# The first loads of a two-layer graph kernel: x over two queues, the first adjacency unit ahead of small operations, no wait for x

## The edit

The quarters of `x` are divided over two queues: SyncE issues quarters 0 and 2, ScalarE issues 1 and 3, ahead of its five loads of constants. GpSimd issues unit 0 of `adjT` before its memsets and the making of the identity. GpSimd no longer waits for the first quarter of `x`, so units 1 to 15 are issued right behind the identity.

```diff
         @block.sync
         def _(sp):
-            for c in range(C):
+            for c in (0, 2):
                 sp.dma_start(x_sb[:, part(c)], x_d[:, part(c)]).then_inc(s_x[c], 16)
...
         @block.gpsimd
         def _(pool):
...
+            load(0)
             pool.memset(b.eps_sb, EPS).then_inc(s_const, 1)
             pool.memset(b.ones_sb, 1.0).then_inc(s_const, 1)
             pool.memset(b.tiny_sb, 1e-15).then_inc(s_const, 1)
...
             pool.affine_select(out=ident, in_=ident, compare_op=ALU.not_equal, fill=1.0, base=0,
                                pattern=[[-1, P]], channel_multiplier=1).then_inc(s_const, 1)
-            load(0)
-            pool.wait_ge(s_x[0], 16)
             for u in range(1, T):
                 load(u)
...
+            for c in (1, 3):
+                act.dma_start(x_sb[:, part(c)], x_d[:, part(c)]).then_inc(s_x[c], 16)
             for dst, src in ((b.w0_sb, W0), (b.b0_sb, b0), (b.b0c_sb, b0c), (b.war_sb, W1T), (b.a_sb, a1)):
                 act.dma_start(dst, src).then_inc(s_ld, 16)
```

## The computation

```python
h = relu(layernorm(x))
x1 = swish(adj @ h @ W + b)            # first product
x = x + swish(adj @ x1 @ W + b)        # second product
h = relu(layernorm(x)); XW = h @ W1
z = leaky_relu((XW @ a_row)[:, None] + (XW @ a_col)[None, :], 0.01)
den = exp(z); num = adj @ den
att = where(num != 0, den / num, 0)
out = x + adj @ (att @ XW)             # last product
```

## Baseline

| what | value |
|---|---|
| time, median of 3 (lowest to highest) | 165.55 us (165.45 to 165.7) |
| the profiled execution's own time | 165.31 us |
| its span in the trace | 163.5 us |
| granted TensorE clock, mean | 0.999 |
| TensorE busy | 145.6 us, 89% of the span |
| VectorE, ScalarE, GpSimd busy | 90.8, 62.3, 30.4 us |
| chain that ended last, TensorE's share | 83% |
| the same chain, share of the load of `adjT` | 5% |

### Profiler output for the unedited kernel

One profiled execution on the slowest core, in us unless ns is written; L12 is line 12 of the kernel. 1 busy time (PEld: TensorE's weight loads), 2 busy tenths in 40 slices (PEclk: granted clock), 3 DMA queues, 4 the chain that ended last, 5 costly groups with the idle time before them and its releaser, 6 DMA issues.

```text
span 163.5 us, 2311 instructions
## 1 busy us (share of the span) xinstructions
PE 145.6 (89%) x841; PEld 114.1 (70%) x841; DVE 90.8 (56%) x242; ACT 62.3 (38%) x119; POOL 30.4 (19%) x58
## 2 busy tenths in 40 slices
PE   0049999899999999999999899879989999999990
PEld 0037877678787788888886546654868889888880
DVE  0786799999999931490636485782477140200310
ACT  2467531111130311534737832983588262000011
POOL 4795000000000400003003265685000000000000
PEclk9999999999999999999999999999999999999999
DMA  4999999999983000000222041203000000000033
GB/s 117 319 422 427 419 407 409 418 423 413 425 306 129 0 0 4 0 2 0 64 67 65 14 116 46 69 0 72 31 0 0 4 0 0 0 0 0 4 134 134
DMA packets 7489, 22.32 MB, mean 137 GB/s; under 512 B 1051, under 2 KB 3772, under 8 KB 5426
## 3 DMA queue, kind: packets, MB, share of 16 engines
q0 software_dynamic: 3040, 17.94, 29.2%
q1 hardware_dynamic: 3856, 4.05, 8.5%
q10 hardware_dynamic: 578, 0.13, 0.5%
HBM read 20.16 MB, written 2.10 MB: 136 GB/s over the span
## 4 chain that ended last, share of the span: by engine, by line
PE 83%; DMA 5%; ACT 4%; DVE 3%; issue 2%; POOL 0%; POOLq 0%; DVEq 0%; ACTq 0%
PE psB L960 10%; PE psB L961 10%; PE psA L991 9%; PE psA L992 9%; PE psB L1239 9%; PE psB L1240 9%; DMA at_r<-adjT 5%; PE psB L1228 3%; PE psA L1228 3%; PE psA L1073 2%; PE psB L1190 2%; PE psB L970 2%; PE psB L979 2%; PE psB L1049 2%; PE psA L1204 1%
## 5 line engine op out<-in xcount | busy, mean ns | idle before, releaser
L960 PE MATMUL psB<-at_r,hi 128*128 128x512 f32 x64 | 28.4, 443 | 10.4 <-DMA at_r<-adjT 10.4
L509 DVE SCALAR_TENSOR_TENSOR odd<-at_r 128x2048 bf16<-128x2048 f32 x16 | 36.6, 2289 | 1.3
L961 PE MATMUL psB<-at_r,lo 128*128 128x512 f32 x64 | 26.5, 414 | 0.0
L991 PE MATMUL psA<-at_r,hi 128*128 128x512 f32 x64 | 26.3, 411 | 0.0
L1239 PE MATMUL psB<-at_r,y_hi 128*128 128x512 f32 x64 | 25.2, 394 | 0.0
L992 PE MATMUL psA<-at_r,lo 128*128 128x512 f32 x64 | 25.1, 392 | 0.0
L1240 PE MATMUL psB<-at_r,y_lo 128*128 128x512 f32 x64 | 25.0, 390 | 0.0
L960 PEld LDWEIGHTS psB<-at_r,hi 128*128 128x128 f32 x64 | 13.1, 204 | 13.8 <-DMA at_r<-adjT 10.7
L961 PEld LDWEIGHTS psB<-at_r,lo 128*128 128x128 f32 x64 | 13.0, 204 | 3.3 <-issue 0.7
L991 PEld LDWEIGHTS psA<-at_r,hi 128*128 128x128 f32 x64 | 12.0, 188 | 3.3 <-DVE lo L499 0.9
L707 DVE SCALAR_TENSOR_TENSOR z_sb<-ub_sb,s_col,z_sb 128x512 f32<-128x512 f32 x12 | 9.0, 754 | 8.8 <-ACT z_sb L909 8.7
(11 more groups left out here) (204 smaller groups left out, 219.3 us busy)
## 6 DMA issues: line engine op xcount, KB each, us to landing
at_r<-adjT POOLq DMA_DIRECT2D x16, 1024.0 KB, 21.7
x_sb<-x SPq DMA_DIRECT2D x4, 256.0 KB, 4.7
outT<-rt_sb SPq DMA_DIRECT2D x4, 256.0 KB, 2.7
rows<-xw_all SPq DMA_DIRECT2D x3, 256.0 KB, 2.3
rt_sb<-xT SPq DMA_DIRECT2D x1, 512.0 KB, 3.8
rows<-xw_all SPq DMA_DIRECT2D x2, 128.0 KB, 1.8
pattern_r<-pattern POOLq DMA_DIRECT2D x1, 256.0 KB, 2.9
plan_sb<-plan SPq DMA_DIRECT2D x1, 246.5 KB, 9.6
```

The source lines that it names most:

```text
L509: dve.scalar_tensor_tensor(odd, tile, 0.5, tile, ALU.is_gt, ALU.not_equal, accum_out=b.odd_sb[:, u:u + 1]).then_inc(s_odd, 1)
L960: pe.matmul(bank(4 + c % 2), hi0[:, t, :], rhs, start=(t == 0), stop=False)
L961: mm = pe.matmul(bank(4 + c % 2), lo0[:, t, :], rhs, start=False, stop=(t == T - 1))
L991: pe.matmul(bank(c), hi1[:, t, :], rhs, start=(t == 0), stop=False)
```

## Timing with the edit

The kernel now needs 1.5% more time.

The changed kernel takes 168.28 us (median, 167.05 to 168.39), the kernel before 165.61 us in the same comparison: ratio 1.0146, 95% interval 1.0098 to 1.0193. It is slower by 1.5%, outside the forecast range. The profiled execution took 168.24 us, with a span of 166.4 us against 163.5.

What follows compares the result with a forecast made beforehand. The prediction took the kernel to be bound by the start of TensorE, whose first matmul waits for unit 0 of adjT. 165.55 less 0.55 us for the earlier first matmul gave 165.0 us, range 164.1 to 166.0.

Steps and rivals of the forecast that it cites:

- Unit 0 would land near 9.2 us and the first matmul start near 9.9: At TensorE's start: adjT's unit 0, issued 1.2 us earlier, lands near 9.2; first matmul at 9.9 instead of 10.44.
- Quarter 0 of x would land 0.7 us later, among three streams, and so make the low part the new condition: Loads before the first matmul: quarter 0 lands near 5.5, its low part ends near 9.9, holding the first matmul.
- The rival that gave 166.3 us: Quarter 0 lands 2 us later, near 6.8; low part near 11.2, TensorE starts 0.75 us later; chance of slower 0.20.
- The later quarters have over 1 us of room and the loads end earlier, so nothing more would be given back: After the first matmul: later quarters of x have over 1 us of room, loads end earlier, so no further loss.
- What the first matmul gains comes out at the end one for one: TensorE hardly stops behind the first matmul, so its 0.55 us gain should shorten the whole time almost one for one.

## Afterwards

### Why the prediction was wrong

**What sets the measured outcome.** The change made the kernel 1.5% slower, 168.28 against 165.61 us, because the last of five loads of constants on ScalarE's queue landed at 18.56 us, and TensorE wanted them at 15.28. It stood for 3.32 us, and then ran at half the granted clock (0.52, the 1.2 GHz level) from 20.07 to 23.60 us, which cost another 1.6 us. With the loads as changed but the small product that first reads these constants moved behind three more units, the kernel took 165.81 us (ratio to before 1.0007, 0.9992 to 1.0023). With only the 512 bytes of one bias moved from ahead of the two constants that this product reads to behind them, it took 165.42 us (0.9987, 0.9971 to 1.0004). Either way the whole loss is gone.

**Why the constants were late.** Two causes met: x ahead in the queue, and the stream started earlier. Two quarters of x went ahead of them in their queue, 288 packets beside the 578 of their own. And GpSimd no longer waited for x, so fifteen more units of adjT were queued from 3.11 us instead of 5.06. By then the queue had moved 46 of 866 packets, where before it had moved 175 of 578: twice as many, 820 against 403, had to pass beside the stream. From 8 to 18 us they passed at 48 a us, one on each DMA engine every 0.33 us, small as they were (481 packets held 0.08 MB). Before, all 578 had passed by 12.2 us. Each part alone costs less. With x put back on one queue and the wait still away, the stop was 0.55 us and the time 166.09, and by its trace the 0.5 us over the kernel before came by VectorE, which waited for x, and not by the stop. With the wait put back and x still on two queues, the time was 167.31, spread from 165.52 to 168.37. With the constants put ahead of the quarters of x, the quarters were late instead, and the time was 175.95.

**Unit 0 would land near 9.2 us and the first matmul start near 9.9.** The start was at 9.65, 0.79 us earlier than before instead of 0.55. That this is near the forecast is in part luck, as two conditions were off in opposite ways: the low part came a microsecond sooner than forecast and dropped out, and unit 0 was issued at 1.27 us, where 0.74 was assumed, and landed 8.4 us later, and its landing stayed the condition that TensorE waited for.

**Quarter 0 of x would land 0.7 us later, among three streams, and so make the low part the new condition.** Wrong in sign: it landed at 4.52 us, 0.26 earlier, and the low part was ready by 8.91. The rival that gave 166.3 us rested on the same step, 2 us late, and was wrong for the same reason; the time was even higher, by something that it did not name.

**The later quarters have over 1 us of room and the loads end earlier, so nothing more would be given back.** This is the step that failed: it put what the change does to the constants at nothing, and that cost the stop of 3.32 us and 1.6 us more behind it. The step looked at the quarters of x and at the units, and not at what else shares their queues. The constants were in the diff, moved behind 512 KB, and the first reader of them stands after two units. The trace before shows no wait for them; its packet counts put them 4.5 us ahead of their reader (12.2 against 16.7 us), room that the change used up. The room of the quarters was misread too: the low part of quarter 3 was done at 18.07 and its first matmul ran at 18.99, which is 0.92 us, and with the reader of the constants moved back TensorE waited 0.71 us for this part. The last unit landed no earlier.

**What the first matmul gains comes out at the end one for one.** Wrong as well, and this alone would have turned a forecast gain into none. With unit 0 alone issued earlier in the kernel before, the first matmul ran 0.68 us earlier, the first block of the second product still started at 28.22 us, and the time was 166.30 us, not lower. Two things cap the gain. VectorE sets when that block starts: it has the four normalised quarters, then four tests of 2.3 us each (a test looks through a whole unit of adjT), then the low part that the block reads. In the kernel before and the five variants without a long stop the block starts 10.16 to 10.21 us after the first test. In the trace before VectorE was busy 9.68 of the 10 us from 20 to 30, and the block started 0.05 us after its low part was done; that TensorE had no long wait there hid that another engine set its time. And the units did not come earlier: TensorE reached unit 4 at 20.80 us before, and with an early start it had to wait for this unit until 20.40 to 20.95 us. Of the units as the change issues them, from 3.1 instead of 5.1 us, unit 3 let SyncE go on at 18.18 instead of 17.90, and the last at 50.51 instead of 49.75. The kernel with the bias moved shows what the early loads are worth when nothing waits for constants: its dense product at 32.76 us is 0.14 us ahead of before, which is the lead of VectorE's first test (17.92 against 18.06 us), got from the earlier x.

**What stays open.** When each constant landed is seen only where an engine waited for it; elsewhere the packet counts of the queue bound it. How the loss divides between the place behind x, the issue 1.1 us later and the earlier stream isn't separated. In the traced execution with the wait put back the queue moved 421 packets between 8 and 10 us, four times the usual rate, and nothing shows why. The longer executions with the wait put back, and the 0.7 us that unit 0 alone costs, have no trace. A kernel with nothing but the split of x, without the early unit 0, was not tried.

### What to carry to other kernels

Before a load is put ahead of others in a queue, list what stands behind it, its first reader and when that reader comes; a wait that the trace doesn't show has a margin that has to be looked up, and the packets that the queue has moved up to a given time give it. While a large stream runs, count the packets ahead, not the bytes: a column of 128 single elements stands for as many as a 64 KB matrix. And a start gained on the busiest engine is worth only as much as the other engines' next hand-over moves with it.

### What the runs showed of the hardware

- On a queue beside the stream of adjT (some 290 to 440 GB/s in all), a load of 1 KB landed 14.8 us after its issue behind two quarters of x, and 13.5 us with only the other constants ahead; a 256 KB quarter of x behind the constants took 14.3 us. First in its queue, a quarter took 3.8 us (4.52 less 0.74).
- Beside the stream that queue moved 48 packets a us, 3 on each DMA engine, when they held 0.08 MB in 481, and 35 a us when they held 0.42 MB in 280. In one execution it moved 421 in 2 us.
- Issuing fifteen 1 MB loads 2 us earlier made neither the third of them nor the last land earlier (18.18 against 17.90, 50.51 against 49.75 us). In the two slices from 9.6 to 12.4 us the changed kernel's DMA moved 292 and 301 GB/s where the kernel before moved 435 and 423; why, no run here isolates. The kernel with the later reader, which has the same loads, shows the same dip (310 and 283 GB/s).
- At the first matmuls the spacing was 0.43 us for 5.9 us in the kernel before and for 3.6 us in the changed one, as in the stretch behind the stop, where the granted clock is 0.52 (the 1.2 GHz level); but the granted clock that the profile gives for the first matmuls is 1.00. The kernel with the bias moved starts at 9.65 us like the changed one, and keeps this spacing 2.5 us longer.
